# Last stage of a four-layer kernel: whole up products, and the input drive of the recurrence formed a chunk at a time

**Trace summary.** One profiled execution on the slowest core, in us unless ns is written; L12 is line 12 of the kernel. 1 busy time (PEld: TensorE's weight loads), 2 busy tenths in 40 slices (PEclk: granted clock), 3 DMA queues, 4 the chain that ended last, 5 costly groups with the idle time before them and its releaser, 6 DMA issues. The chain is left out here.

```text
span 1309.3 us, 42133 instructions
## 1 busy us (share of the span) xinstructions
PE 1198.6 (92%) x18136; PEld 946.4 (72%) x18136; DVE 805.0 (61%) x1823; ACT 622.5 (48%) x1168; POOL 335.7 (26%) x311
## 2 busy tenths in 40 slices
PE   4699999999999888499999999999989989999995
PEld 2466666767665443159999999999977777777773
DVE  6887887878875979956666665666632332323322
ACT  2377777777767879333333333333323333333331
POOL 1446445544452679600000000000020101111100
PEclk9799999999999989799999999999999999999995
DMA  9013221212212100059999999999600000000000
GB/s 358 2 51 98 68 81 50 99 50 73 76 50 82 65 0 1 0 212 396 379 366 366 360 368 370 359 369 363 224 12 13 13 20 13 21 13 21 21 13 19
DMA packets 77096, 180.41 MB, mean 138 GB/s; under 512 B 3824, under 2 KB 14192, under 8 KB 76656
## 3 DMA queue, kind: packets, MB, share of 16 engines
q1 hardware_dynamic: 76912, 177.72, 37.6%
HBM read 156.47 MB, written 20.97 MB: 136 GB/s over the span
## 5 line engine op out<-in xcount | busy, mean ns | idle before, releaser
L1416 ACT ACTIVATE g<-ph,b 128x256 f32<-128x256 f32 x256 | 121.6, 475 | 247.9 <-PE ph L1605 247.8
L1813 DVE STREAM_TRANSPOSE preT<-pr 128x64 f32<-128x64 f32 x256 | 64.0, 250 | 234.7 <-PE pr L1716 234.0
L693 DVE TENSOR_REDUCE mx<-pR 128x4 f32<-128x1024 f32 x128 | 156.4, 1225 | 65.0 <-PE pR L899 63.6
L1525 DVE CAST ghi<-g 128x256 fp32r<-128x256 f32 x256 | 74.8, 292 | 128.2 <-ACT g L1416 128.0
L1733 PE MATMUL phs<-xf,raw 128*32 128x128 f32 x3584 | 144.0, 275 | 10.5 <-issue 10.4
L1789 ACT ACTIVATE hs<-preT 128x32 f32<-128x32 f32 x256 | 58.7, 229 | 197.7 <-DVE preT L1813 196.0
L1621 PE MATMUL py<-ghi,w 128*128 128x256 f32 x512 | 145.7, 285 | 1.7 <-DVE glo L1527 1.6
L1603 PE MATMUL ph<-xhi,w 128*128 128x256 f32 x512 | 145.3, 284 | 0.0
L1604 PE MATMUL ph<-xlo,w 128*128 128x256 f32 x512 | 144.9, 283 | 0.0
L1622 PE MATMUL py<-glo,w 128*128 128x256 f32 x512 | 144.9, 283 | 0.0
L1623 PE MATMUL py<-ghi,w 128*128 128x256 f32 x512 | 144.9, 283 | 0.0
(11 more groups left out here) (219 smaller groups left out, 2461.2 us busy)
## 6 DMA issues: line engine op xcount, KB each, us to landing
w<-weight_halves SPq DMA_DIRECT2D x128, 1024.0 KB, 8.0
weight_halves<-wparts SPq DMA_DIRECT2D x32, 512.0 KB, 4.0
modw<-in_ew SPq DMA_DIRECT2D x32, 256.0 KB, 4.7
xn<-in_x_tok SPq DMA_DIRECT2D x4, 1024.0 KB, 11.8
XT<-in_x_dm SPq DMA_DIRECT2D x2, 2048.0 KB, 14.4
out_dm<-staged SPq DMA_DIRECT2D x16, 256.0 KB, 2.4
raw<-in_sw SPq DMA_DIRECT2D x2, 1024.0 KB, 7.5
modw<-in_mod_w SPq DMA_DIRECT2D x1, 768.0 KB, 7.1
```

Of the source, the lines that this page charges most:

```text
L693: nc.vector.reduce_max(mx[:, :, 2 * j:2 * j + 2].rearrange("p t s -> p s t"), pR[k][:].rearrange("p s (t k) -> p s t k", t=TC), AX.X).then ...
L1416: nc.scalar.activation(g[:, t % RING], ph[t % RING][:, 0:T], ACT.Gelu_apprx_tanh, bias=b1[:, n, f:f + 1]).then_inc(gelu_done, 1)
```

**Timings so far.**

| | before |
|---|---|
| time, median of 3 runs | 1312.1 us (1312.03 to 1315.19) |
| profiled execution: time, span | 1311.1 us, 1309.3 us |
| instructions in the span | 42133 |
| PE busy over the span | 1198.6 us (92%), 18136 matmuls |
| ACT, DVE busy over the span | 622.5 us (48%), 805.0 us (61%) |
| DMA queue q8, kind instruction | 144 packets, 2.36 MB |
| last stage | about 955 us to the end of the span |
| PE busy from 1000 to 1250 us | 46.4, 46.3, 45.9, 47.2, 47.1 us of each 50 |
| granted PE clock, 1000 to 1250 us, and 1250 to 1309 us | 1.00, and 0.78 |

**Reference program.**

```python
shared = gelu(c @ sw1 + sb1) @ sw2 + sb2      # layer 2, D=256 -> H=1024 -> 256
...
xw = einsum('ntd,dh->nth', x, Wx) + b         # layer 3: the drive of every step
def step(prev_h, xw_t):
    next_h = tanh(xw_t + prev_h @ Wh)
    return (next_h, next_h)
_, hs = scan(step, h0, swapaxes(xw, 0, 1))    # 256 steps, one after the other
x = x + swapaxes(hs, 0, 1)
```

**Modification.** The up product of a block is one matmul of 256 columns per weight strip, no longer two of 128. The drive of a whole chunk is formed at once, by weights from `wx` in strips with `x` of the chunk as the moving operand (256 columns), in a PSUM bank of its own (`pds`); ScalarE copies it with the bias into SBUF (`drv`), laid out by pairs, and VectorE transposes a pair's part into the pair's bank, where it copied the bias before. Only the first chunk keeps the old way. The quota per step and the order of the filling work are laid out anew: the drive of a chunk is part of the filling work.

```diff
@@ -1643,7 +1643,6 @@
     QW = P // QD
     RING = 3
     PAIRS = T // 2
-    HALF = N // 2
     KEEP = 4
     st = ExitStack()
     with st:
@@ -1658,6 +1657,9 @@
         py = ps(st, "pys", [P, DC, 512])
         pr = [ps(st, f"pr{q}", [P, 512]) for q in range(2)]
         steps = [t[:, 0:DC * QW] for t in pr]
+        drv = sb(st, "drv", [P, 2, CH // 2, DC * QW])
+        pd = ps(st, "pds", [P, DC, N])
+        drive_ok, drv_ready = sem(st, "drive_ok"), sem(st, "drv_ready")
         bias_tile = sb(st, "bias_tile", [P, DC * QW])
         bias_rows, bias_kept, bias_set = (sem(st, n) for n in ("bias_rows", "bias_kept", "bias_set"))
         zeroed, row1_set, h_ready, step_done, pre_ready, half_added, x_ready = (
@@ -1672,18 +1674,28 @@
 
         def quota(k):
 
-            return 3 if k >= 4 * CH and k % 4 == 2 else 4
+            return 5 if k % 8 in (1, 4, 6) or k < CH and k % 2 else 4
 
         def order():
 
             for c in range(FIRST, NCH):
                 for n in range(FC + 2):
                     if n < FC:
-                        for a in range(2 * DC):
-                            yield 1, (("up", c, n) if a == 2 * DC - 1 else None)
+                        for k in range(DC):
+                            yield 2, (("up", c, n) if k == DC - 1 else None)
                     if n >= 2:
                         for m in range(DC):
                             yield 2, (("down", c, n - 2) if m == DC - 1 else None)
+                    if n == (3 if c == FIRST else 2):
+                        for d in range(1 if c == FIRST else c - 1, c):
+                            for m in range(DC):
+                                for k in range(DC):
+                                    yield 2, (("drive", d, m) if k == DC - 1 else None)
+            for n in range(3):
+                yield 4, ("pause", n, 0)
+            for m in range(DC):
+                for k in range(DC):
+                    yield 2, (("drive", NCH - 1, m) if k == DC - 1 else None)
 
         counts, ended, left, item = [0] * T, {}, 0, order()
         for k in range(T):
@@ -1694,7 +1706,9 @@
                 counts[k] += 1
                 ended[what] = k
 
-        gelus_in, adds_in = ({k: [] for k in range(T)} for _ in range(2))
+        gelus_in, adds_in, drives_in = ({k: [] for k in range(T)} for _ in range(3))
+        for c in range(1, NCH):
+            drives_in[ended["drive", c, DC - 1]].append(c)
         for c in range(FIRST, NCH):
             for f in range(FC):
                 gelus_in[ended["up", c, f]].append((c, f))
@@ -1708,6 +1722,8 @@
         @block.tensor
         def _(pe):
             def recur(k):
+                if k % 2 == 0 and k >= CH:
+                    pe.wait_ge(bias_set, k // 2 + 1)
                 pe.wait_ge(h_ready, k + 1)
                 prev = hs[:, (k - 1) // CH % 2, (k - 1) % CH]
                 dst = steps[k // 2 % 2].rearrange("p (k q) -> p k q", q=QW)
@@ -1739,13 +1755,11 @@
                 for n in range(FC + 2):
                     if n < FC:
                         pe.wait_ge(gelu_ok, FC * (c - FIRST) + n + 1)
-                        for a in (0, HALF):
-                            for k in range(DC):
-                                moving = xf[:, c % 2, k].rearrange("p b t -> p (b t)")[:, a:a + HALF]
-                                i = strips(ph[n % RING][:, a:a + HALF], raw1[:, k, n * P:(n + 1) * P], moving, k == 0, k == DC - 1)
-                                if k == DC - 1 and a > 0:
-                                    i.then_inc(up_ok, 1)
-                                yield
+                        for k in range(DC):
+                            i = strips(ph[n % RING][:, 0:N], raw1[:, k, n * P:(n + 1) * P], xf[:, c % 2, k], k == 0, k == DC - 1)
+                            if k == DC - 1:
+                                i.then_inc(up_ok, 1)
+                            yield
                     if n >= 2:
                         f = n - 2
                         pe.wait_ge(gelu_ok, FC * (c - FIRST) + f + RING + 1)
@@ -1756,10 +1770,28 @@
                             if m == DC - 1:
                                 i.then_inc(down_ok, 1)
                             yield
+                    if n == (3 if c == FIRST else 2):
+                        for d in range(1 if c == FIRST else c - 1, c):
+                            yield from drive_of_chunk(d)
+
+            def drive_of_chunk(c):
+
+                pe.wait_ge(x_ready, c + 1)
+                if c > 1:
+                    pe.wait_ge(drv_ready, DC * (c - 1))
+                for m in range(DC):
+                    for k in range(DC):
+                        i = strips(pd[:, m], wx[:, k, m * P:(m + 1) * P], xc[:, c % 2, k].rearrange("p t b -> p (t b)"), k == 0, k == DC - 1)
+                        if m == DC - 1 and k == DC - 1:
+                            i.then_inc(drive_ok, 1)
+                        yield
 
             def all_ffn():
                 for c in range(FIRST, NCH):
                     yield from ffn(c)
+                for _ in range(3):
+                    yield
+                yield from drive_of_chunk(NCH - 1)
 
             pe.wait_ge(ex["wxh_in"], 32)
             work = all_ffn()
@@ -1772,7 +1804,7 @@
             drive(0)
             for k in range(T):
                 recur(k)
-                if k % 2 == 0 and k // 2 + 1 < PAIRS:
+                if k % 2 == 0 and k + 2 < CH:
                     drive(k // 2 + 1)
                 for _ in range(counts[k]):
                     next(work, None)
@@ -1796,6 +1828,13 @@
                     act.wait_ge(down_ok, FC * (c - FIRST) + f + 1)
                     nc.scalar.activation(g[:, f % KEEP], ph[f % RING][:, 0:N], ACT.Gelu_apprx_tanh,
                                          bias=vec("sb1", f, f + 1)).then_inc(gelu_ok, 1)
+                for c in drives_in[k]:
+                    act.wait_ge(drive_ok, c)
+                    if c > 2:
+                        act.wait_ge(bias_set, CH // 2 * (c - 1))
+                    for m in range(DC):
+                        nc.scalar.activation(drv[:, c % 2, :, QW * m:QW * (m + 1)], pd[:, m].rearrange("p (t b) -> p t b", b=QW),
+                                             ACT.Identity, bias=vec("rnn_b", m, m + 1)).then_inc(drv_ready, 1)
 
         @block.vector
         def _(dve):
@@ -1813,7 +1852,12 @@
                 nc.vector.transpose(preT[:, k % 2], steps[k // 2 % 2]).then_inc(pre_ready, 1)
                 if k % 2 == 1 and k // 2 + 2 < PAIRS:
                     dve.wait_ge(pre_ready, k + 1)
-                    nc.vector.tensor_copy(steps[k // 2 % 2], bias_tile[:]).then_inc(bias_set, 1)
+                    c, pair = (k + 3) // CH, (k + 3) % CH // 2
+                    if c == 0:
+                        nc.vector.tensor_copy(steps[k // 2 % 2], bias_tile[:]).then_inc(bias_set, 1)
+                    else:
+                        dve.wait_ge(drv_ready, DC * c)
+                        nc.vector.transpose(steps[k // 2 % 2], drv[:, c % 2, pair]).then_inc(bias_set, 1)
 
             def add_x(c, m):
                 s = c % 2
```

**Estimate beforehand.** The prediction took TensorE's instruction delivery to bound the last stage, about 350 us; afterwards steps would total 303 us, 47 less, minus 5 for ScalarE's copies: 42 us faster, 1270 us, range 1256 to 1298.

**Outcome.** New time over old: 0.972, so faster.

| | before | after |
|---|---|---|
| time, median of 4 runs each | 1312.92 us | 1276.36 us |
| ratio, 95% interval | 1 | 0.972 (0.9702 to 0.9739) |
| profiled execution: time, span | 1311.1, 1309.3 us | 1275.2, 1273.4 us |
| instructions, matmuls on PE | 42133, 18136 | 35846, 14904 |
| first to last transpose of the recurrence | 348.2 us | 314.1 us |

The change made the kernel 36.6 us faster. The last two lines of the table are worked out from the starts of VectorE's 256 transposes of the recurrence (one in each step) in the two timelines: the 224 middle steps, 16 to 239, went from 1.367 us on average to 1.206. Of the 35.9 us between the two profiled executions, 34.1 lie in the recurrence. The other 1.8 lie ahead of its first transpose, which starts anywhere from 953.2 to 957.2 us in the six traces of this case.

The account below looks back on a forecast made before the run.

Parts of the forecast that it names:

- The main cause: Last stage: gaps put down to issue are TensorE waiting for its next block of instructions, about 128 matmuls with weight loads.
- The forecast's period, 3.85 us: Last stage before the change: a block of TensorE instructions arrives about every 3.85 us, its matmuls done sooner.
- 90 blocks: Last stage before the change: 11,520 matmuls make 90 blocks, at 3.85 us each 346 us, the whole stage.
- the columns cost the same, whole or in halves: TensorE, last stage: columns streamed stay equal; means of 228, 275 and 380 ns for 64, 128 and 256 columns.
- 1.18 was forecast: Last stage after the change: steps with filling work average 1.18 us, the limit once instruction fetching no longer is.
- steps with a quota of 4 at 1.10 us and of 5 at 1.28: Last stage after the change: the two kinds of step that make the average of 1.18 us.
- 234 steps: Last stage: 234 steps make 276 us; the 22 last, partly at the lower clock, 27; together 303 us.
- 5 us were taken back for ScalarE's 30 copies: ScalarE, last stage: 30 new copies, each like a gelu of 0.47 us, hold up some tanhs; gain cut to 42 us.
- The strongest way to slower: Wider filling matmuls and copies lengthen steps to 1.3 or 1.6 us; kernel takes 1319 us; chance of slower 0.05.

**Why the prediction was right, and where it was off.**

The forecast was 1270 us, 42 less; measured were 1276.4 us, 36.6 less.

The main cause is the one forecast: before the change, the last stage ran at the pace at which TensorE's instructions arrive, some 129 matmuls with their weight loads every 3.7 us, and the change has fewer instructions for the same columns. Four things show it. Leaving out half of the columns of the filling work, with all instructions kept, left the time at 1310.96 us (ratio 0.9999, 0.9979 to 1.0019), and TensorE's gaps grew from 36.6 to 73.8 us instead. Whole up products alone, 1,792 matmuls fewer and nothing else, brought 1267.6 us and left 0.6 us of gaps. With the up products put back into halves under the new drive, the gaps came back, 11.7 us of them, and the time was 1293.8 us. And in the kernel before, each of the 65 gaps ended 1.2 to 1.6 us after a 16 KB packet of instructions had landed.

The forecast's period, 3.85 us, was read from one pair of gaps and is a little long: the packets start 3.72 us apart on average. Its 90 blocks then make 335 us and not 346, still most of the recurrence's 348.2 us.

The Trainium skill, "Runtime: NRT & Kernel Launch", section "Instruction fetch mechanics", has instructions streamed to an engine in blocks of 16 KiB, 256 instructions, the next fetched while the present one runs. The trace agrees closely: some 258 instructions lie from gap to gap, and 2.36 MB in 144 packets are 16.4 KB each. The same section of the Trainium skill holds crossing a block to be mostly hidden, since instructions are dispatched more slowly than they arrive. The measurement here says otherwise, and decides: 65 gaps, 36.6 us in all, in 350 us.

The forecast took it that the columns cost the same, whole or in halves, and the chunk's drive the same as the pairs'. No run shows each apart, but the sum held: with the gaps gone, the 224 middle steps (16 to 239 of the 256) took 263.6 us, 1.177 each, in the run that also moved the wait for the bank, and 1.179 with the up products whole and the old drive; 1.18 was forecast. That 1.18 was made up of steps with a quota of 4 at 1.10 us and of 5 at 1.28; by these figures, five and three of eight, it should have been 1.17, 2 us less over 234 steps. The steps are not of that kind either: beside the recurrence they hold two or three pieces of filling work, of eight matmuls of 256 columns each. With the wait moved, those with two took 1.09 us, those with three 1.52, and 13 of the one to 3 of the other in 16 steps make 1.17 again.

The step that was mis-sized is what then limits, those 1.18 us a step. With the change as made the middle steps took 1.206. The forecast did not see that the even steps now wait for two semaphores ahead of their first weight load, for the state and for the pair's bank. In the trace the wait for the state is then an instruction of its own, 0.051 us long, in 120 steps. Those steps start 0.34 us behind the start of the tanh, the others 0.28. Moving the wait for the bank behind the matmuls of the step before took 6.5 us off the recurrence (314.1 to 307.6 us). That is more than the 5.4 us by which the kernel's gain fell short of the forecast 42, and most of the 7.9 us by which the recurrence's own gain did (34.1 us).

Two more terms were off and partly cancel. The first 16 steps, counted at 1.18 us like the others, took 24.1 us in place of 18.9, for they have more filling work and still the old drive; with whole up products alone and the old quota they took 20.5. And 5 us were taken back for ScalarE's 30 copies. In the kernel after, seven tanhs start late, 0.19 to 0.61 us behind VectorE's transpose where the others start 0.03 behind it. All seven come right behind a pair of copies, and they lose 1.7 us together. So the copies do hold up some tanhs, as forecast, but cost a third of the 5 us.

So the new drive, the larger part of the diff, brought nothing on top of the whole up products: 1276.4 us with it (ratio 0.972), 1267.6 without (0.967). Once the instructions arrive in time, taking away 1,440 more matmuls saves no columns and no chain; it cost the second wait and a fuller first chunk. By the recurrence's own time (314.1 against 304.0 us) that is 5.9 us in the middle steps, 3.7 in the first 16, 0.6 at the end.

The strongest way to slower, wider matmuls and copies that lengthen every step to 1.3 us or 1.6, did not come: the steps with two pieces of filling work stayed at 1.09 and 1.15 us in the kernel after, and those with three at 1.52.

**What to carry to other kernels.**

Idle time of TensorE put down to nothing, at a fixed distance in instructions, points to the instruction stream as the limit. Then fewer and wider matmuls pay even where they stream as many columns, and only until a block lasts longer than its delivery. Test it by leaving out columns and keeping the instructions: if the time stays, the work was not the limit. And put a wait that is long fulfilled on an instruction off the chain, not beside the wait that ends last. The releaser that the profile names for such a pair need not be the one that held: look at a step where that releaser is absent.

**What the runs showed of the hardware.**

A second wait ahead of a weight load of TensorE cost 0.06 us behind the one that ended last, although its semaphore had reached its count two steps before: 0.34 for 0.28 us, on every second step. In the trace the wait that ended last is then an instruction of its own, 0.051 us long. Whether the two waits in the other order would save this was not tested.

TensorE's instructions came in packets of 16 KB that started 3.72 us apart on average in the kernel before and took 0.9 to 1.8 us each. The next packet started 1.0 to 1.9 us after the end of each gap, and a gap ended 1.2 to 1.6 us after a landing. So the pace was not set by the transfer alone.

The edge of this limit is sharp: at 39 matmuls in a step of 1.18 us (a block in 3.87 us) 0.6 us of gaps were left, at 41 in the 1.21 us that a middle step of the changed kernel takes (3.8 us a block) there were 11.7 us, and at 47 there were 36.6 us.

Half of the streamed columns did not lower the granted clock, 1.00 from 1000 to 1250 us. After the filling work had ended, it fell to 0.50 (at 1283 us in the kernel before), and a step grew from 1.06 to 1.29 us.
